# The first attention takes the bound of its kept weights from sorted halves, and TensorE counts the ranks

**Profiler page.** The page is one execution under the profiler, slowest core; times in us unless marked ns, Lnnn a source line. Parts: engine busy times, 40 slices in busy tenths (PEclk is TensorE's granted clock), DMA queues, the critical chain, the costliest instruction groups (busy, mean ns, idle before and its releaser), DMA issues.

```text
span 617.4 us, 11685 instructions
## 1 busy us (share of the span) xinstructions
PE 421.8 (68%) x2862; PEld 327.1 (53%) x2865; DVE 484.7 (79%) x2474; ACT 322.6 (52%) x879; POOL 362.7 (59%) x642
## 2 busy tenths in 40 slices
PE   4334475444455347979799798753999999999900
PEld 2222353332334223335688686531699999999900
DVE  6999999999999945996799999976056655666626
ACT  4333554444433538983467555412367777777600
POOL 6766677666886542626533245557367777777630
PEclk9965565555555559996899998865999999999955
DMA  8940011000000000000893000000223222222139
GB/s 219 242 118 17 19 27 26 18 18 18 18 18 2 1 0 2 1 0 2 279 367 150 18 19 19 19 20 10 45 47 75 74 73 75 69 70 70 60 112 323
DMA packets 52627, 42.54 MB, mean 69 GB/s; under 512 B 29288, under 2 KB 47376, under 8 KB 52176
## 3 DMA queue, kind: packets, MB, share of 16 engines
q1 hardware_dynamic: 45664, 29.40, 16.4%
q0 software_dynamic: 4768, 10.28, 5.3%
q10 hardware_dynamic: 2128, 2.10, 1.1%
HBM read 32.07 MB, written 9.70 MB: 68 GB/s over the span
## 4 chain that ended last, share of the span: by engine, by line
DVE 27%; POOL 10%; issue 9%; PE 7%; ACT 4%; DMA 3%; DVEq 3%; SPq 0%; POOLq 0%; ACTq 0%
PE bank L679 6%; POOL rsx L664 4%; DVE oT L1743 3%; DVE wT L1818 3%; POOL slot_table L641 3%; DVE o_t L1807 3%; DVE nmax L1623 2%; DVE st L1831 2%; DVEq L1805 2%; DMA WR<-result 2%; ACT R L1190 2%; DVE EPB L1626 1%; DVE tmp L1826 1%; POOL rsx L663 1%; DVE mvx L1832 1%
## 5 line engine op out<-in xcount | busy, mean ns | idle before, releaser
L679 PE MATMUL bank<-K,xT 128*128 128x256 f32 x64 | 32.2, 657 | 69.1 <-ACT xT L1066 69.1
L679 PEld LDWEIGHTS bank<-xT,EPB 128*128 128x128 f32 x624 | 75.6, 192 | 3.5 <-issue 1.5
L679 PE MATMUL bank<-xT,EPB 128*128 128x128 f32 x624 | 76.1, 275 | 1.1 <-ACT xT L1279 1.1
L1356 DVE MATCH_REPLACE8 EPB<-top,EPB 128x64 f32<-128x64 f32 x384 | 75.3, 204 | 0.0
L679 PE MATMUL bank<-R,K 128*128 x312 | 73.6, 379 | 0.0
L476 POOL TENSOR_SCALAR rs<-mv 128x1 f32<-128x1 f32 (+1 forms) x68 | 15.4, 226 | 89.3 <-DVE mv L1397 38.6
L679 PEld LDWEIGHTS bank<-K,xT 128*128 128x128 f32 x64 | 18.3, 315 | 77.9 <-ACT xT L1066 75.2
L679 PEld LDWEIGHTS bank<-R,K 128*128 128x128 f32 x312 | 56.3, 190 | 6.1
L1339 DVE MAX8 top<-EPB 128x8 f32<-128x64 f32 x384 | 54.3, 204 | 0.0
L1818 DVE SCALAR_TENSOR_TENSOR wT<-tmp,mvx,R 128x256 f32<-128x256 f32 x39 | 19.7, 505 | 43.7 <-POOL rsx L664 43.7
L672 POOL DMA_INDIRECT wT<-tokens,tab x39 | 41.5, 1064 | 15.9 <-DMA tab<-slot_table 8.5
(11 more groups left out here) (254 smaller groups left out, 1260.4 us busy)
## 6 DMA issues: line engine op xcount, KB each, us to landing
WR<-in_fside_Bx8xSxS_dram SPq DMA_DIRECT2D x16, 256.0 KB, 3.0
WR<-in_L_ffn_w_dram SPq DMA_DIRECT2D x2, 2048.0 KB, 12.3
R<-in_L_ffn_w_dram SPq DMA_DIRECT2D x2, 2048.0 KB, 21.6
X<-in_x_dram SPq DMA_DIRECT2D x4, 512.0 KB, 5.4
tokens<-XN SPq DMA_DIRECT2D x16, 128.0 KB, 1.7
WR<-result SPq DMA_DIRECT2D x3, 512.0 KB, 8.3
WR<-result ACTq DMA_DIRECT2D x3, 512.0 KB, 9.0
out_dram<-X SPq DMA_DIRECT2D x3, 512.0 KB, 7.1
```

Of the source, the lines that this page charges most:

```text
L679: return nc.tensor.matmul(out, lhsT, rhs, start=start, stop=stop)
L1356: last = V.match_replace(w0[:, t % 2, h * S2:(h + 1) * S2], top8[:, r % 2, h], src[:, h * S2:(h + 1) * S2], LOWEST)
```

**Old kernel.**

| | us |
|---|---|
| time before, median of 3 runs | 620.76 (620.38 to 621.88) |
| the profiled execution's own time | 619.32 |
| its span | 617.4 |
| VectorE busy in the span | 484.7 |
| TensorE busy | 421.8 |
| GpSimd busy | 362.7 |
| ScalarE busy | 322.6 |

**Task.**

```python
scores = jnp.einsum('bhqd,bhkd->bhqk', qh, kh)
probs = jax.nn.softmax(scores, axis=-1)
rank = jnp.argsort(jnp.argsort(-attention_weight, axis=-1), axis=-1)
top_mask = (rank < TOP_K).astype(probs.dtype)          # TOP_K = 32 of 64
probs = probs * top_mask
probs = probs / (jnp.sum(probs, axis=-1, keepdims=True) + RENORM_EPS)
out = jnp.einsum('bhqk,bhkd->bhqd', probs, vh)
```

**Change tried.** For each row the 64 weights are split into two halves, and the pairwise maxima and minima are formed (`halve`); ScalarE negates the maxima (`negate`). Of the minima and of the negated maxima VectorE takes the 16 largest in order, in two rounds over 32 elements (`best`, `drop`). From these two sorted lists comes the 32nd largest weight (`cut_pairs`, `cut_least`). GpSimd subtracts it from the weights (`exceed`), TensorE transposes the differences (`over_transpose`), ScalarE takes their signs and the positive part of the signs, and TensorE sums those with constant matrices, with the index of the key added, into a number that is under 32 where the weight is kept (`count`). VectorE compares it and multiplies by the exponentials (`keep`). The search runs one tile ahead of the rest: tile 0 is done before the loop. The output of the values has one PSUM bank instead of two, since the ranks take the other. The weights have four buffers instead of three. The constants of the count are built by GpSimd at the start; other constant work of GpSimd is spread over iterations 1 to 4; the reciprocal root takes three instructions instead of four for a single tile. Some semaphores are merged. The diff, cut to its core:

```diff
             def load_aw(t):
-                if t >= 3:
-                    sp.wait_ge(topk_done, t - 2)
+                if t >= 4:
+                    sp.wait_ge(over_ready, t - 3)
                 b, tb = t // TB, t % TB
-                sp.dma_start(aw[:, t % 3].rearrange("p (h k) -> p h k", h=H0),
-                             fside[b, :, tb * P:(tb + 1) * P, :].rearrange("h p k -> p h k")).then_inc(ld_aw[t % 3], 16)
+                sp.dma_start(aw[:, t % 4].rearrange("p (h k) -> p h k", h=H0),
+                             fside[b, :, tb * P:(tb + 1) * P, :].rearrange("h p k -> p h k")).then_inc(ld_aw[t % 4], 16)
...
+            nc.gpsimd.memset(ident_b[:], 0.0)
+            nc.gpsimd.memset(one_row, 1.0)
+            link(nc.gpsimd.iota(key_i.rearrange("p (h k) -> p h k", h=H0), pattern=[[0, H0], [1, S2]], base=0,
+                                channel_multiplier=0))
+            nc.gpsimd.tensor_copy(key_row, key_i)
+            link(nc.gpsimd.memset(count_m, 0.0))
+            for half in range(2):
+                r = slice(half * S2, (half + 1) * S2)
+                link(nc.gpsimd.memset(count_m[r, :, r], 1.0))
+                link(nc.gpsimd.affine_select(out=count_m[r, 1, r], in_=count_m[r, 1, r], compare_op=ALU.is_ge, fill=-1.0,
+                                             base=0, pattern=[[-1, S2]], channel_multiplier=1))
+            nc.gpsimd.affine_select(out=ident_b[:], in_=ident_b[:], compare_op=ALU.not_equal, fill=1.0, base=0,
+                                    pattern=[[-1, P]], channel_multiplier=1)
+            link(nc.gpsimd.affine_select(out=count_m[:, 0], in_=count_m[:, 0], compare_op=ALU.is_ge, fill=0.0, base=-1,
+                                         pattern=[[1, P]], channel_multiplier=-1))
+            nc.gpsimd.affine_select(out=count_m[:, 0], in_=count_m[:, 0], compare_op=ALU.not_equal, fill=-float(S2),
+                                    base=0, pattern=[[-1, P]], channel_multiplier=1).then_inc(consts, 1)
...
-            def keep_top(t):
+            def exceed(t):
                 u = t % 2
-                pool.wait_ge(topped, t + 1)
-                pool.wait_ge(exp0, t + 1)
+                pool.wait_ge(cut_ready, t + 1)
                 if t >= 2:
-                    pool.wait_ge(p0_tr, t - 1)
-                link(nc.gpsimd.tensor_scalar(p0[:, u], w0[:, u], LOWEST, None, ALU.is_equal))
-                nc.gpsimd.tensor_tensor(p0[:, u], p0[:, u], e0[:, u], ALU.mult).then_inc(p0_ready, 1)
+                    pool.wait_ge(over_tr, t - 1)
+                nc.gpsimd.tensor_tensor(over[:, u].rearrange("p (h k) -> p h k", h=H0),
+                                        aw[:, t % 4].rearrange("p (h k) -> p h k", h=H0),
+                                        cut[:, u].unsqueeze(2).to_broadcast([P, H0, S2]), ALU.subtract).then_inc(over_ready, 1)
+            exceed(0)
...
+            def over_transpose(t):
+                pe.wait_ge(over_ready, t + 1)
+                pe.wait_ge(xT_ready, min(t + 2, NT))
+                if t == NT - 1:
+                    pe.wait_ge(signsT_ready, t)
+                for j in range(KP0):
+                    last = nc.tensor.transpose(PS[6][:, j * P:(j + 1) * P], over[:, t % 2, j * P:(j + 1) * P], ident[:])
+                last.then_inc(over_tr, 1)
+            def count(t):
+                if t == 0:
+                    pe.wait_ge(consts, 2)
+                else:
+                    pe.wait_ge(p0_ready, t)
+                matmul(PS[4][:], one_row, key_row, start=True, stop=False)
+                pe.wait_ge(signsT_ready, t + 1)
+                for j in range(KP0):
+                    for g in range(2):
+                        last = matmul(PS[4][:, j * P:(j + 1) * P], signsT[:, t % 2, g, j * P:(j + 1) * P], count_m[:, g],
+                                      start=False, stop=(j == KP0 - 1 and g == 1))
+                last.then_inc(counted, 1)
...
+                if it < NT:
+                    over_transpose(it)
+                if 0 <= t:
                     pe.wait_ge(p0T_ready, t + 1)
                     if t == 0:
                         pe.wait_ge(v0_ready, 1)
-                    if t >= 2:
-                        pe.wait_ge(o0_ready, t - 1)
+                    if t >= 1:
+                        pe.wait_ge(o0_ready, t)
                     for j in range(KP0):
-                        last = matmul(PS[3 + u][:, j * 2 * VW0:(j + 1) * 2 * VW0], p0T[:, u, j * P:(j + 1) * P],
+                        last = matmul(PS[3][:, j * 2 * VW0:(j + 1) * 2 * VW0], p0T[:, u, j * P:(j + 1) * P],
                                       V0[:, b, j].rearrange("p a w -> p (a w)"))
                     last.then_inc(pv0, 1)
+                if it < NT:
+                    count(it)
                 if 1 <= it <= 4:
                     w = it - 1
...
+            def negate(t):
+                act.wait_ge(halved, t + 1)
+                top = halves[:, t % 2, 1]
+                nc.scalar.activation(top, top, ACT.Copy, scale=-1.0).then_inc(negated, 1)
...
+                if it + 1 < NT:
+                    evac_x(it + 1)
                 t = it - 2
                 if 0 <= t < NT:
                     act.wait_ge(rso_ready, t + 1)
                     normalise(o_t[:, t % 2], o_t[:, t % 2], 1, t).then_inc(on_ready, 1)
-                if it + 1 < NT:
-                    evac_x(it + 1)
+                if it + 2 < NT:
+                    act.wait_ge(rs0_ready, it + 3)
+                    norm0(it + 2)
+                t = it - 3
+                if 0 <= t < NT:
+                    act.wait_ge(rs1_ready, t + 1)
+                    normalise(XN[:, t], X[:, t], 2, t).then_inc(xn1_ready, 1)
+                if it + 2 < NT:
+                    negate(it + 2)
                 t = it - 1
                 if 0 <= t < NT:
                     act.wait_ge(p0_tr, t + 1)
                     if t >= 2:
                         act.wait_ge(pv0, t - 1)
                     nc.scalar.activation(p0T[:, t % 2], PS[2][:], ACT.Copy).then_inc(p0T_ready, 1)
+                if it < NT:
+                    act.wait_ge(over_tr, it + 1)
+                    if it >= 2:
+                        act.wait_ge(counted, it - 1)
+                    u = it % 2
+                    link(nc.scalar.activation(signsT[:, u, 0], PS[6][:], ACT.Sign))
+                    nc.scalar.activation(signsT[:, u, 1], signsT[:, u, 0], ACT.Relu).then_inc(signsT_ready, 1)
+                if it < NT:
+                    u = it % 2
+                    act.wait_ge(nmax0, it + 1)
+                    if it >= 2:
+                        act.wait_ge(p0_ready, it - 1)
+                        act.wait_ge(o0_ready, it - 1)
+                    for h in range(H0):
+                        last = nc.scalar.activation(e0[:, u, h * S2:(h + 1) * S2], PS[u][:, h * S2:(h + 1) * S2], ACT.Exp,
...
-            HALF = H0 // 2
-            def top_max(t, r, half):
-                if r == 0 and half == 0:
-                    dve.wait_ge(ld_aw[t % 3], 16 * (t // 3 + 1))
-                if r >= 1:
-                    wait_step(at["replaced", half])
-                src = aw[:, t % 3] if r == 0 else w0[:, t % 2]
-                for h in range(half * HALF, (half + 1) * HALF):
-                    last = V.max(top8[:, r % 2, h], src[:, h * S2:(h + 1) * S2])
-                if r == 1 and half == 1:
-                    last.then_inc(topk_done, 1)
+            def halve(t):
+                dve.wait_ge(ld_aw[t % 4], 16 * (t // 4 + 1))
+                w = aw[:, t % 4].rearrange("p (h a k) -> p h a k", h=H0, a=2)
+                V.tensor_tensor(halves[:, t % 2, 1], w[:, :, 0], w[:, :, 1], ALU.max)
+                V.tensor_tensor(halves[:, t % 2, 0], w[:, :, 0], w[:, :, 1], ALU.min).then_inc(halved, 1)
+            def best(t, a, r):
+                if r == 1:
+                    wait_step(at["dropped", a])
+                elif a == 0:
+                    dve.wait_ge(halved, t + 1)
                 else:
-                    at["top", half] = mark(last)
-            def top_replace(t, r, half):
-                if r == 1 and half == 1:
-                    dve.wait_ge(topk_done, t + 1)
-                else:
-                    wait_step(at["top", half])
-                if r == 0 and half == 0 and t >= 2:
-                    dve.wait_ge(p0_ready, t - 1)
-                src = aw[:, t % 3] if r == 0 else w0[:, t % 2]
-                for h in range(half * HALF, (half + 1) * HALF):
-                    last = V.match_replace(w0[:, t % 2, h * S2:(h + 1) * S2], top8[:, r % 2, h], src[:, h * S2:(h + 1) * S2],
-                                           LOWEST)
-                if r == TOP // 8 - 1 and half == 1:
-                    last.then_inc(topped, 1)
-                else:
-                    at["replaced", half] = mark(last)
+                    dve.wait_ge(negated, t + 1)
+                for h in range(H0):
```

(173 more changed lines are left out.)

121 lines of the change are left out of this document (67 added, 54 removed).

**Effect.** Faster: a run takes 6.2% less time than it did.

| | before | after |
|---|---|---|
| time, median, us | 620.57 | 582.11 (581.26 to 582.60) |
| ratio, 95% interval | | 0.9379 (0.9356 to 0.9402) |
| span of the profiled execution, us | 617.4 | 580.5 |
| end of the first attention in it, us | 228.0 | 190.9 |
| VectorE busy up to there, us | 216.4 | 174.9 |

A forecast was written before the change was run, and what follows sets the result against it. VectorE was taken to bound the first attention: 2.6 us less over 16 tiles is 42 us, minus 10 us for the deeper pipeline, leaving about 32 us and a forecast of 589 us, range 577 to 603.

The forecast's parts named there:

- VectorE sets the pace of the first attention: In the first attention VectorE is busy 13.00 of 13.00 us a tile, so what leaves it leaves the time.
- What VectorE saves: First attention, per tile: search and new steps 7.4 us instead of 10.4; tile 10.4 us after gaps, 42 us over 16 tiles.
- the allowance: VectorE's tile in the first attention: taken as 10.4 us instead of 10.0, for shorter gaps to hide dependent steps.
- The mis-sized term: Both ends of the first attention: 10 us taken off for first tile's search before the loop and last tile's rank wait.
- The other engines stay below: First attention, per tile: TensorE some 9.2 us at the low clock, ScalarE about 7.5, both below VectorE's 10.4.
- The price of the nine products: TensorE, per tile of the first attention: nine small products added, an estimated 1.6 us.
- The rival: First attention: chain from subtraction to comparison longer than 12.9 us; at 13.5 us a tile, 631 us; chance of slower 0.05.
- GpSimd: First attention, per tile: GpSimd, at 9.30 us, loses 1.5 and 1.3 us and gets one subtraction of about 1.3 us.

**Why the prediction was right.**

It said 589 us, 577 to 603, and the kernel takes 582.11 us. The main cause, as forecast, is that VectorE sets the pace of the first attention and has 41.5 us less to do there: it is busy 174.9 us up to the stage's end instead of 216.4. The stage ends 37.1 us earlier (190.9 instead of 228.0 us), and what follows takes 389.6 us as it took 389.4. That VectorE's work is what counts is shown from both sides: with the maxima made to read 64 elements again, 17 us more work by the sum, the stage got 16.4 us longer and the kernel took 598.4 us; and the kernel before with only one of its four rounds left out, and nothing moved to other engines, took 597.0 us, 21 us less than the kernel before on the same chip.

- **What VectorE saves.** The estimate was 3.0 us a tile from fixed and per-element parts of the instructions, of which 0.4 us were given back for gaps between dependent steps: 2.6 us, 42 us in all. Measured: 41.5 us of busy time. The maximum over 32 elements cost 0.094 us (estimate 0.095), the replacement with its load 0.16 us (0.165), the comparison 0.6 us. By these the search fell from 32 x 0.127 + 32 x 0.193 = 10.2 us to 32 x 0.094 + 16 x 0.16 = 5.6 us a tile. Two thirds of that are the 16 replacements that are gone (16 x 0.193 = 3.1 us), one third is the shorter rows. New are the pairwise maximum and minimum (0.33 us each when undisturbed), the comparison and two small steps of 0.21 us, 1.7 us together, so the starts give 3.0 us, or 48 us over the tiles. That 6 us of this got lost again was allowed for, but for another reason than it happened: VectorE has no idle gap in a steady tile of 10.6 us. 4.3 us of the loss are pairwise maxima and minima that lasted longer while GpSimd worked (last section), which the prediction did not have. That the allowance fits so well is luck.
- **The mis-sized term.** 10 us were taken off for the deeper pipeline: the first tile's search ahead of the loop and the last tile's wait for its ranks. The traces show 4.4 us: VectorE's idle time went from 11.6 to 16.0 us. The search ahead of the loop costs nothing of its own, since its work was already in the sum over 16 tiles and VectorE is not idle in it. Most of what was lost is at the end, where VectorE waits 6.6 us in two waits for GpSimd's addition instead of 3.2 us in one; 0.9 us is one wait at 33 us for the last load of the feed-forward part. With 4.4 in place of 10 the sum is about 583 us, and these 5.6 us are most of what lies between the forecast and the measured time.
- **The other engines stay below.** Forecast for a tile: TensorE 9.2, ScalarE 7.5 us of 10.4. The price of the nine products in it, 1.6 us, came from no row. Measured: 8.4, 7.2 and, for GpSimd, 7.6 us of 10.6, with TensorE's granted clock at 0.50, its lower level of 1.2 GHz, in that tile.
- **The rival** was a chain of subtraction, transposes, signs, counts and comparison longer than 12.9 us, at 631 us. (The 12.9 stands in no row; the tile in the rows has 13.0.) It didn't come: with transposes, signs and counting left out altogether the kernel took 585.4 us, no less than with them, so they lie beside VectorE. The search leads by one tile, which gives them a whole tile of time.
- **GpSimd** was forecast to lose 1.5 us a tile, from 9.3 to about 7.8, and was taken as out of the way. It is nearer than that: with one 1.5 us instruction per tile put back the kernel took 585.8 us and the stage ended 4.4 us later, for 25 us of work.
- **Not foreseen:** VectorE's relief is not handed on by itself. The kernel before with one round left out, 2.6 us per tile, gained 21 us of a possible 41, and 24 us at the stage's end in its trace. Of the 17 us missing there, 8.5 went where five dependent steps lost the instructions between them (1.44 instead of about 0.9 us a tile), and 8.3 into longer waits for GpSimd's addition and for the product with the values. Neither making the mask on VectorE instead of GpSimd (606.9 us) nor a change in ScalarE's order (596.4 us) gave those back. So the shorter work on VectorE is shown to be the cause of a gain, but in the old order of the work 17 of 41 us were lost, while in the changed kernel 37 of 41.5 us reach the stage's end. What in its order does that is open. ScalarE's part is worth at most some 4 us (583.3 us with the old order). The schedule of VectorE, with the search one tile ahead, was not undone by itself.

**What to carry to other kernels.**

Where one engine is busy from end to end of a stage, count its work by the distances between starts in the trace, each instruction's fixed part apart from its elements. Work moved to engines with room can be free: here nine small products, four transposes and two sign instructions per tile, which replace sixteen replacements and half of each row, cost no time that a run without them showed. Room is not all there is to it, though: GpSimd was busy 7.6 of 10.6 us, and 1.5 us more per tile on it cost 4 of 25 us. For a pipeline that becomes one tile deeper, take off only the new idle time of the bounding engine at both ends, not the work that is merely done earlier. After shortening, look for dependent short steps that have lost the instructions between them.

**What the runs showed of the hardware that I had not expected.**

A VectorE instruction with two inputs in SBUF can be held by a GpSimd instruction. The pairwise minimum takes 0.42 us by itself, and in 7 of the 16 tiles of the kernel after, 0.83 to 0.95 us. Timelines of VectorE and GpSimd in the kernel after, one tile with 0.42 and one with 0.94 us:

```profile
114.89 0.42 DVE L1412 TENSOR_TENSOR EPB<-WR 128x256 f32<-128x256 f32 x1
115.22 0.42 DVE L1413 TENSOR_TENSOR EPB<-WR 128x256 f32<-128x256 f32 x1
...
125.25 0.94 DVE L1413 TENSOR_TENSOR EPB<-WR 128x256 f32<-128x256 f32 x1
```

```profile
114.90 1.43 POOL L615 TENSOR_SCALAR R<-R 128x768 bf16<-128x768 int16 x1
...
125.12 0.78 POOL L570 TENSOR_TENSOR X<-X,o_t 128x256 f32<-128x256 f32 x1
125.99 0.89 POOL L615 TENSOR_SCALAR R<-R 128x768 bf16<-128x768 int16 x1
```

At 125.25 us GpSimd's addition had begun 0.13 us earlier, and VectorE's minimum ended 0.29 us after it. At 114.89 us VectorE's maximum was first by 0.01 us, it and the minimum behind it kept their 0.42 us, while GpSimd's instruction took 1.43 instead of 0.89 us. This is as the Trainium skill says in "SBUF — State Buffer", section "SBUF: two separate sides": the two share a pair of ports, held by whichever comes first for a whole instruction, and on VectorE's side it concerns, besides its two-port modes, instructions with two SBUF inputs. These rows agree with it. In this kernel it is worth an estimated (640 - 419 + 465 - 416) ns x 16 = 4.3 us: 640 and 465 ns are the means of minimum and maximum, 419 and 416 ns what they take undisturbed. It also bears on the kernel with the counting left out, whose comparison has both inputs in SBUF: there comparison, minimum and maximum together took 3.0 us more.
